# Decoder block: second tokens and key weight ahead of the norm rows in the DMA queue, GpSimd weight splits reordered

**Profile.** The page is one execution under the profiler, slowest core; times in us unless marked ns, Lnnn a source line. Parts: engine busy times, 40 slices in busy tenths (PEclk is TensorE's granted clock), DMA queues, the critical chain, the costliest instruction groups (busy, mean ns, idle before and its releaser), DMA issues.

```text
span 208.9 us, 2904 instructions; the slowest of 8 cores (204.4 to 208.9 us)
## 1 busy us (share of the span) xinstructions
PE 189.7 (91%) x1062; PEld 160.6 (77%) x1062; DVE 152.7 (73%) x292; ACT 117.7 (56%) x192; POOL 81.7 (39%) x62
## 2 busy tenths in 40 slices
PE   6869999999995699999999999899999999999950
PEld 5646977997784489968799989867788877878940
DVE  2265799987899988999683772379898794576664
ACT  3475359686783003352768994675977738912220
POOL 2005828999979219401010000441786710012221
PEclk9995799999999889999999999999999999999995
DMA  4999999400159209999300000000000000001111
GB/s 154 255 309 180 332 311 345 171 5 0 48 98 222 37 14 205 240 220 295 141 3 0 2 0 3 0 0 0 0 6 0 0 0 0 3 0 50 50 41 61
DMA packets 12558, 19.84 MB, mean 95 GB/s; under 512 B 2688, under 2 KB 4928, under 8 KB 12544
## 3 DMA queue, kind: packets, MB, share of 16 engines
q1 hardware_dynamic: 12304, 19.53, 34.7%
q10 hardware_dynamic: 144, 0.10, 0.1%
q0 software_dynamic: 96, 0.03, 0.1%
HBM read 18.58 MB, written 1.05 MB: 94 GB/s over the span
## 4 chain that ended last, share of the span: by engine, by line
PE 59%; DVE 16%; POOL 11%; DMA 4%; issue 4%; SPq 3%; ACT 2%; POOLq 0%; DVEq 0%
PE bank L847 32%; PE bank L1013 11%; PE bank L837 10%; DMA xin<-in_x_dram 4%; POOL wq L440 3%; DVE x_hl L1245 3%; PE bank L976 3%; DVE tix L1369 2%; PE bank L900 2%; DVE top L1368 1%; POOL rstd L427 1%; POOL wo L440 1%; POOL xb L418 1%; POOL wv L440 1%; DVE fx L1245 1%
## 5 line engine op out<-in xcount | busy, mean ns | idle before, releaser
L440 POOL TENSOR_TENSOR dec_lo<-dec_raw,dec_hi 128x2048 fp32r<-128x2048 f32 x2 | 9.2, 4612 | 31.1 <-DVE act L1245 23.4
L1013 PE MATMUL bank<-gT,enc_hi 128*128 128x256 f32 (+1 forms) x104 | 18.7, 310 | 0.3 <-ACT gT L528 0.3
L431 POOL TENSOR_TENSOR rstd<-var,mhalf 128x1 f32<-128x1 f32 x8 | 4.4, 552 | 33.3 <-DVE var L1569 33.3
L1013 PEld LDWEIGHTS bank<-gT,enc_hi 128*128 128x128 f32 x104 | 14.9, 191 | 1.4 <-DVE x L1405 0.6
L1245 DVE TENSOR_TENSOR act<-sig,act 128x512 fp32r<-128x512 f32 (+1 forms) x11 | 7.1, 643 | 11.5 <-ACT sig L735 11.4
L837 PE MATMUL bank<-wq,fx 128*128 128x512 f32 x48 | 13.5, 436 | 2.2 <-DVE fx L1245 2.0
L837 PEld LDWEIGHTS bank<-wq,fx 128*128 128x128 f32 x48 | 9.9, 212 | 5.2 <-DVE fx L1245 2.6
L847 PE MATMUL bank<-k,e1b 128*128 128x512 f32 (+1 forms) x36 | 13.4, 380 | 0.5 <-DVE k L1496 0.5
L1533 DVE SCALAR_TENSOR_TENSOR eh<-bank,eh 128x512 fp32r<-128x512 f32 x16 | 10.7, 686 | 3.5 <-ACT eh L763 3.4
L427 POOL TENSOR_TENSOR rstd<-var,mhalf 128x2 f32<-128x2 f32 x6 | 4.7, 780 | 21.6 <-DVE var L1280 21.6
L847 PE MATMUL bank<-k,e1a 128*128 128x512 f32 (+1 forms) x36 | 12.9, 367 | 0.0
(11 more groups left out here) (240 smaller groups left out, 555.6 us busy)
## 6 DMA issues: line engine op xcount, KB each, us to landing
enc_raw<-in_L_ffn_enc_w_dram SPq DMA_DIRECT2D x2, 1024.0 KB, 13.2
e1a_raw<-in_L_ffn_e_w_dram SPq DMA_DIRECT2D x2, 1024.0 KB, 11.6
dec_raw<-in_L_ffn_dec_w_dram SPq DMA_DIRECT2D x2, 1024.0 KB, 15.7
cin<-in_ctx_dram SPq DMA_DIRECT2D x2, 512.0 KB, 13.3
wk_raw<-in_L_xattn_wk_dram SPq DMA_DIRECT2D x1, 1024.0 KB, 11.9
wv_raw<-in_L_xattn_wv_dram SPq DMA_DIRECT2D x1, 1024.0 KB, 17.3
wq_raw<-in_L_xattn_wq_dram SPq DMA_DIRECT2D x1, 1024.0 KB, 18.1
wo_raw<-in_L_xattn_wo_dram SPq DMA_DIRECT2D x1, 1024.0 KB, 15.5
```

Of the source, the lines that this page charges most:

```text
L431: nc.gpsimd.tensor_tensor(rstd2[:, k, i:i + 1], var2[:, k, i:i + 1], mhalf[:, 0:1], ALU.pow).then_inc(s["rstd2"], 1)
L440: nc.gpsimd.tensor_tensor(lo, raw, hi, ALU.subtract).then_inc(s["pool_lo"], 1)
L1013: mm = nc.tensor.matmul(enc_bank(k, tokens)[:, tokens], enc[i][:, c, here], gT[:, j, c, tokens], start=(i, j, c) == (0, 0, 0), stop=j == 1 ...
```

**Old kernel.**

| what | value |
|---|---|
| time, median of 3 runs | 210.68 us (208.74 to 211.45) |
| profiled execution, its own time | 210.72 us |
| span of its slowest core (core 2) | 208.9 us |
| spans of cores 0 to 7 | 204.4, 205.1, 208.9, 206.0, 208.7, 205.3, 205.6, 207.6 us |
| mean granted TensorE clock of cores 0 to 7 | 0.989, 0.978, 0.964, 0.980, 0.965, 0.980, 0.989, 0.964 |
| busy on core 2 | TensorE 189.7 us (91%), VectorE 152.7 (73%), ScalarE 117.7 (56%), GpSimd 81.7 (39%) |
| DMA | 19.84 MB, mean 95 GB/s |

**Task.**

```
# layer 1: state space block
xp = x @ Wp + bp
h  = scan(h = lam * h + B_param * xp)            # over the 256 positions
z  = (h @ C_param per head) @ Wo + bo + x
x  = layernorm(x + layernorm(z) * gamma + beta)
# layer 2: autocorrelation attention (16 heads of 32)
Q, K, V = x @ wq, ctx @ wk, ctx @ wv
corr = irfft(rfft(Q) * conj(rfft(K)))            # over the 256 positions
w, lags = softmax(top_k(corr, 5)), top_k indices
out = sum_i w_i * (V gathered at (t - lag_i) % 32)
x  = layernorm(x + out @ wo)
# layer 3: feed-forward with 8 experts, top 2, sigmoids, layer norm
x  = layernorm(x + ffn(x))
```

**Modification.** Four things are changed. In the DMA queue the second sequence's tokens (xin1), dft and wk now stand ahead of beta, with xin1 first. GpSimd makes the rests of wk ahead of `shifted(0)`, and those of wq ahead of `shifted(1)`; before wq it waits until VectorE has made the rests of the first normed tokens (`x1_lo`) and of the second context (`ctx_lo`). ScalarE rounds the context after w2 and the state. TensorE runs the first keys as one function with both row halves interleaved, in the order hi hi, fx rest x wk hi, fx hi x wk rest, and the first queries in that same order of passes.

```diff
@@ -351,10 +351,10 @@
                 sp.dma_start(w2_raw, t["L0_attn_Wo"]).then_inc(s["w2_in"], 16)
                 sp.dma_start(cin[0], cv[0]).then_inc(s["c_in0"], 16)
                 sp.dma_start(bo_raw[lower, :], t["bo_rows"]).then_inc(s["bo_in"], 16)
+                sp.dma_start(xin[1], xv[1]).then_inc(s["x_in1"], 16)
+                sp.dma_start(flat(dft_raw), t["dft"]).then_inc(s["dft_in"], 16)
+                sp.dma_start(wk_raw, dram3(t["L0_xattn_wk"])).then_inc(s["wk_in"], 16)
                 sp.dma_start(beta, t["attn_ln"][D:].partition_broadcast(P)).then_inc(s["beta_in"], 16)
-                sp.dma_start(flat(dft_raw), t["dft"]).then_inc(s["dft_in"], 16)
-                sp.dma_start(xin[1], xv[1]).then_inc(s["x_in1"], 16)
-                sp.dma_start(wk_raw, dram3(t["L0_xattn_wk"])).then_inc(s["wk_in"], 16)
                 sp.dma_start(gamma, t["attn_ln"][0:D].partition_broadcast(P)).then_inc(s["gamma_in"], 16)
                 sp.dma_start(wv_raw, dram3(t["L0_xattn_wv"])).then_inc(s["wv_in"], 16)
                 sp.dma_start(cin[1], cv[1]).then_inc(s["c_in1"], 16)
@@ -453,21 +453,23 @@
                         nc.gpsimd.tensor_tensor(dst, raw, hi, ALU.subtract).then_inc(s["prep_lo"], 1)
                     pool.wait_ge(s["prep_lo"], PREP_LO)
 
+                pool.wait_ge(s["ctx_lo"], 1)
+                weight("wk0")
+                weight("wk1")
                 pool.wait_ge(s["beta_in"], 16)
                 pool.wait_ge(s["x_in0_last"], 16)
-                pool.wait_ge(s["ctx_lo"], 1)
                 shifted(0)
-                weight("wk0")
-                weight("wk1")
                 root(0)
                 pool.wait_ge(s["h_lo"], 2)
                 weight("wv0")
                 root(1)
                 weight("wv1")
-                shifted(1)
                 root(3)
+                pool.wait_ge(s["x1_lo"], TT)
+                pool.wait_ge(s["ctx_lo"], 2)
                 weight("wq0")
                 weight("wq1")
+                shifted(1)
                 weight("idft")
                 prepared()
                 root(4)
@@ -669,15 +671,15 @@
                 nc.scalar.activation(loaded[:, 0:1], loaded[:, 2:3], ACT.Sigmoid)
                 act.wait_ge(s["tab_in"], 16)
                 nc.scalar.activation(kept[:, :], decay, ACT.Sigmoid).then_inc(s["lam0"], 1)
+                x_rounded(0)
                 weight("wp")
-                x_rounded(0)
 
                 nc.scalar.activation(loaded[:, 1:2], loaded[:, 2:3], ACT.Exp)
                 act.wait_ge(s["bo_in"], 16)
                 rounded(bo_rows[lower, :], bo_raw[lower, :], s["rows_hi"])
-                context_rounded(0)
                 weight("w2")
                 state(0)
+                context_rounded(0)
                 weight("dft")
                 c_rounded(0)
                 x_rounded(1)
@@ -921,14 +923,30 @@
                         pe.wait_ge(s["krx0"], 1)
                     transform(x1_hl, DQ[b], s["dq_made"], ("x1_hi", halves(2 * b)), ("x1_lo", halves(2 * b)))
 
-                def projected(w, bk, r, done, rounded, rest, weight):
+                WEIGHT_LAST = ((0, 0), (1, 0), (0, 1))
+
+                def projected(w, bk, r, done, rounded, rest, weight, passes=STATIONARY_LAST, second=None):
                     products([(bank[bk][:, :], [(lambda k, f=f: fx[:, k, f, r * P:(r + 1) * P], lambda k, f=f: w[:, k, f, :])
-                                                for f in range(C)])], STATIONARY_LAST, done, rounded, rest, weight)
+                                                for f in range(C)])], passes, done, rounded, rest, weight, second)
 
                 def keys(b, r):
                     if b:
                         pe.wait_ge(s["fxk_lo"], 2 * b + r + 1)
                     projected(wk, FK[b][r], r, s["fk_made"], ("fxk_hi", halves(2 * b)), ("fxk_lo", halves(2 * b)), "wk")
+
+                def first_keys():
+                    for p, (i, j) in enumerate(WEIGHT_LAST):
+                        for f in range(C):
+                            if f % 2 == 0:
+                                if j:
+                                    ready(f"wk{f // 2}")
+                                else:
+                                    pe.wait_ge(s[("fxk_hi", "fxk_lo")[i]], f // 2 + 1)
+                            for r in range(2):
+                                mm = nc.tensor.matmul(bank[FK[0][r]][:, :], fx[:, i, f, r * P:(r + 1) * P], wk[:, j, f, :],
+                                                      start=p + f == 0, stop=p == 2 and f == C - 1)
+                                if p == 2 and f == C - 1:
+                                    mm.then_inc(s["fk_made"], 1)
 
                 def queries(b):
                     if b:
@@ -937,7 +955,10 @@
                     for r in range(2):
                         if not b:
                             pe.wait_ge(s["fxq_lo"], r + 1)
-                        projected(wq, FQ[b][r], r, s["fq_made"], ("fxq_hi", halves(2 * b)), ("fxq_lo", halves(2 * b)), "wq")
+                        if b:
+                            projected(wq, FQ[b][r], r, s["fq_made"], ("fxq_hi", halves(2)), ("fxq_lo", halves(2)), "wq")
+                        else:
+                            projected(wq, FQ[b][r], r, s["fq_made"], ("fxq_hi", halves(0)), None, "wq", WEIGHT_LAST, ("fxq_lo", 2))
 
                 def values(b, i):
                     pe.wait_ge(s["cT_lo"], 2 * b + 2)
@@ -1037,8 +1058,7 @@
                 ssm_out(0)
                 keys_transformed(0)
                 ssm_in(1)
-                keys(0, 0)
-                keys(0, 1)
+                first_keys()
                 ssm_out(1)
                 values(0, 0)
                 values(0, 1)
```

**Outcome.** New time over old: 1.0071, so slower.

| what | before | after |
|---|---|---|
| time, median of 20 runs each | 211.6 us | 212.01 us |
| ratio after to before, 95% interval | | 1.0071 (1.0042 to 1.0100) |
| profiled execution, its own time | 210.72 us | 212.27 us |
| spans of cores 0 to 7 | 204.4, 205.1, 208.9, 206.0, 208.7, 205.3, 205.6, 207.6 | 207.5, 210.5, 208.4, 210.5, 207.2, 207.4, 208.0, 209.6 |

What follows compares the result with a forecast made beforehand. TensorE was taken to bound the kernel. For the slowest core, 4 us less about 1 us given back makes 3 us; 3.6 us was taken as most likely, giving 207.1 us, range 204.3 to 210.2.

Steps and rivals of the forecast that it cites:

- The step that failed: At GpSimd's query weight: started 2.4 us earlier with xb moved behind it, it keeps up with TensorE despite its new wait.
- strongest way to the other side: Wait for both splits holds query weight; late xb slips second residual and second keys 3 us: 212 us, no separate chance.
- the wait for the second tokens and the low clock behind it: TensorE's head: 512 KB queued behind the tokens, 1.7 us, removes most of the 2.01 us wait and likely the low clock.
- the early gain: At the head on core 2: some 4 us, cut to about 3 by later xb, the rest carried through a 91% busy stream.
- the first residual waiting for xb: After the head: both xb, 2.4 us each, come later, the first residual waits for GpSimd; about 1 us given back.
- The VectorE split of two tiles: At the head, over GpSimd's xb: the split taking 3.54 us should fall to near 1.5 us.

**Why the prediction was wrong.**

The prediction said 207.1 us (204.3 to 210.2), 3.6 us of gain; measured were 212.01 us and a ratio to the kernel before of 1.0071 (1.0042 to 1.0100), no gain and at most a small loss.

**Main cause.** GpSimd's xb (x + beta, 2.4 us) of the second tokens was moved behind the split of the query weight, which in turn waits for two splits of VectorE. xb then starts at 43.6 instead of 34.6 us (medians of eight cores), VectorE's residual of the second tokens waits for it 2.3 to 3.5 us (3.4 on core 0), and TensorE's transposes of the second context wait 1.6 to 2.8 us behind that. With xb alone put back ahead of the query weight, and the wait for the splits kept, the ratio to the kernel before fell from 1.0071 to 0.9911 (0.9865 to 0.9957), some 3.4 us. The kernel before with only this part of the change gave the same middle as the whole change: second residual at 46.0 us and second keys at 53.4 us in both; it took 212.3 us (two runs) against 210.3 (three runs of the kernel before).

**The step that failed** is the sentence that the query weight, started 2.4 us earlier for the xb moved behind it, keeps up with TensorE in spite of its new wait. It took the 2.4 us of xb as time won and priced the wait at nothing. On core 0 the wait is 4.28 us of an idle GpSimd, so the query weight started later (39.06 against 37.2 us; medians 38.9 against 38.1), and the question was put to the wrong consumer: TensorE never waited for the query weight, in either kernel. The one with a deadline was xb, which VectorE needs at about 43 us. Its end can be summed from the profile before: the two splits end at 38.4 us on core 0, and 4.8 us of wq and 2.4 us of xb end at 45.6, against a residual that started at 42.8 us. The prediction named this very mechanism as its strongest way to the other side, with 212 us, but left it outside its range, which ends at 210.2. That its 212 us met the measured 212.01 is in part luck: it put the slip of the second residual and the second keys at 3 us, and the medians slipped by 1.6 and 2.2 us.

**Right: the wait for the second tokens and the low clock behind it.** The prediction said that 512 KB queued behind the second tokens would bring them 1.7 us earlier, and that most of TensorE's 2.01 us wait and the low clock behind it would go. The tokens' transposes ended 1.7 us earlier (14.8 instead of 16.5 us, medians), as summed. Before, core 2 had a granted clock of 0.62 in the 5.3 us behind that wait, and cores 4, 5 and 7 had a drop there too (0.68, 0.68 and 0.51); after, core 2 shows 1.00 there. From 14 to 27 us only core 3 is below full after, at 0.95.

**Missed: the low clock came back behind the new waits.** In the kernel after, core 0:

```profile
48.50:51.00 2.50, 0.00 (x0) 0.00 (x0) 2.46 (x7) 0.62 (x1) 2.27 (x4) 1.00 0.00 0
51.00:53.50 2.50, 1.07 (x8) 0.86 (x8) 1.82 (x4) 2.50 (x5) 2.50 (x2) 1.00 0.00 0
53.50:57.00 3.50, 3.44 (x8) 2.79 (x9) 2.95 (x5) 3.40 (x6) 3.50 (x2) 0.52 0.00 0
57.00:61.00 4.00, 4.00 (x20) 3.25 (x20) 3.67 (x4) 1.83 (x5) 2.53 (x2) 1.00 0.34 131
```

TensorE (first pair of columns behind the length) is idle for the first 2.5 us and busy for 1.07 of the next 2.5; then the clock (third number from the end) is 0.52, close to the lower of the two levels, 1.2 GHz, and 8 matmuls run in 3.5 us where 20 run in the next 4. The second keys took 7.36 to 8.6 us on five cores and 5.7 us on the other three. The length of the waits alone does not decide it: cores 2 and 4 waited alike (1.7 and 1.4 us), and core 2 kept the full clock in that stretch where core 4 fell to 0.56. The Trainium skill, TensorE: Matmul & The Clock Gate, section What's actually happening, says that the clock has just these two levels and is set by how busy TensorE has recently been; by that the trace agrees, and a wait can cost more than its length. The first inverse transform starts 3.9 us late (median), yet the median span grew by 2.4 us and that of the slowest core by 1.6. Right behind that transform TensorE waited 1.4 to 2.2 us for VectorE's next split of x on all eight cores of the kernel before; after, five cores no longer wait there, and the other three wait 1.4 us. And the slowest core of before, core 2, had run the first keys 3 us behind core 0 (25.9 against 22.9 us), which the new head took away.

**Wrong in size: what the early gain is worth.** The prediction carried some 3 us of it through to the end. TensorE's first keys started 2.1 us earlier, the transform of x (the DFT of the first normed tokens) only 0.5 us (medians). What took it was not the one named (the first residual waiting for xb), but VectorE's second scan: it starts just after GpSimd's first xb has begun, and takes 2.55 instead of 0.68 us on core 0. xb runs to 25.23 us and the scan ends at 25.78, 0.55 us behind it, which looks like an operation that is held until xb is done and not one that is slowed. Behind the scan stands the rest of the state (hs); GpSimd's rest of the value weight waits 0.93 us for hs on every core, and TensorE's value products then wait twice for that weight, 0.6 to 0.7 us each on every core, where before they waited on none. With the second xb back in its place and the first left out, the scan took 0.68 us on core 0 and the transform of x started 1.8 us earlier than with the first xb in. The Trainium skill, SBUF — State Buffer, section Who interferes with whom, says that a VectorE instruction with two SBUF inputs contends with a GpSimd instruction that reads SBUF, and that the port pair they share is an exclusive lock; by that the trace agrees: the scan reads lam and u from SBUF. And even that 1.8 us left the ratio at 0.9911 (0.9887 to 0.9935), where it was 0.9911 with the first xb in. Part of it may have met the landing of the raw query weight near 29 us, for which ScalarE then waited 0.9 to 2.1 us on five cores, and which is not in the prediction's sum; where the rest went stays open.

**Right in size, worth nothing.** The VectorE split of two tiles that took 3.54 us on core 2 was to fall to near 1.5, and is 2 x 0.69 us there. On core 0 it had taken 1.28 us already, behind a variance operation (var) of 2.22 us; now it waits 0.92 and 1.07 us for ScalarE, and its end is 37.4 us, where it was 37.3. TensorE gains nothing by it: it starts the transform of x right behind its value products, at 37.07 us on core 0.

**What to carry to other kernels.**

When a job is moved behind another in an engine's order, look at who needs the moved job and when, not at who needs the one that was brought forward, and add to its new start every wait that now stands ahead of it. A cheap job with a late deadline (xb, 2.4 us) can be laid into an idle stretch; put behind a wait it makes another engine's pace its own. And a gain at the head is worth only what is left of it at the next place where engines meet: here a 2.4 us GpSimd operation, moved beside VectorE's scan, used up most of 2.1 us.

**What the runs showed of the hardware.**

A tiny VectorE operation can take as long beside a GpSimd operation as a large one. In the changed kernel with the second xb put back ahead of the query weight, core 0 has the variance operation (var, two elements in each partition) at 2.04 us instead of 0.17, and the scan ahead of it at 0.68, while on core 1 the scan takes 2.40 and var 0.17. It looks as if the one caught is the one that meets GpSimd's first xb: from the start of the scan to the next operation in line behind var it is 2.81 us on core 0 and 2.64 on core 1, against 0.93 where nothing is held (core 0 with the first xb left out as well). On core 0:

```profile
23.01 0.68 DVE L1317 TENSOR_TENSOR_SCAN h<-lam,u 128x256 f32<-128x256 f32 x1
...
23.86 2.04 DVE L1300 TENSOR_SCALAR var<-mv 128x2 f32<-128x2 f32 x1
```

GpSimd's xb of that core ran from 23.08 to 25.87 us, and var ended at 25.90.
